# Two layers of attention and feed-forward on eight cores: folded keys, later group chunks, and score halves issued as a pair

## The chip, the cores and the metric

The kernel runs on one Trainium2 chip, as the same program on all 8 cores. Each core owns 4 of 32 batch entries, which are 256 rows of 256 values (2 tiles of 128 rows). The cores don't talk to each other. The metric is the device time in microseconds of the slowest core. A core has five engines with a queue of instructions each: TensorE (PE), VectorE (DVE), ScalarE (ACT), GpSimd (POOL) and SyncE (SP, which here only issues DMAs). An engine runs its queue strictly in the order written; semaphores order the engines among each other.

## The reference

`x` goes through two layers, each an attention over a context of 2048 tokens (or 64 per batch entry) and a feed-forward.

```python
x = x + L0_xattn(layernorm(x), ctx)   # q, k, v rounded to 8 bits, softmax over all 2048 tokens,
                                      # probabilities rounded to 255 levels, 16 heads of 16
x = x + L0_ffn(layernorm(x))          # ternary w1, w2, w3 from tanh(w / mean|w|);
                                      # h = silu(w1 rmsnorm(x)) * (w2 rmsnorm(x)), inputs rounded to 8 bits
x = x + L1_xattn(layernorm(x), ctx)   # latent attention: q_c = x W_dq, kv_c = kv W_kvc
#   score = (q_c W_uq) . (kv_c W_uk) + rope(q_c W_qr) . rope(kv_c W_kr), 16 heads, keys of the own entry, masked
x = x + L1_ffn(layernorm(x))          # weights ternary per group of 64, silu(gate) * up, rms_norm, projection
```

## The kernel before

Each stage is one block; all engines end a block before the next begins. In the order of time:

**`l0_keys_values`** (0 to 69 us). SP loads the inputs one behind another (lines 310 to 322). PE keeps itself busy with 24 small products (L892) until the first tokens are there, then makes keys in four groups of four tiles (`keys(g)`, L342), queries between them, and values. DVE rounds a group to 8 bits (L562 to L569); ACT and POOL cut it into three bf16 parts (L442, L446, L527, L529); PE transposes 20 tiles (`turn`, L394) into three banks that DVE and ACT empty alternately (`move_tiles`, L579, L457). ACT also makes the tanh of three weight matrices (`cut_weights`, L468), and the values are rounded (L509, L626 to L630) and transposed (L406, L634).

**`l0_attention`** (69 to 167 us). 32 head-and-tile iterations. PE makes 2048 scores per row in two halves of 1024 (`score(n, c)`, L967) into three slots; DVE scales each half and takes its minimum (L1021), with a small bias (L1026) behind the two; ACT takes the exponential into bytes (L1050); PE transposes the bytes in pairs (`turn`, L977) into one bank, from which ACT, or DVE every third time, moves them (L943, L941); POOL spreads them (L1089); PE weighs the values (`weigh`, L991). PE's order in an iteration is `score(n,0)`, `turn(n-3)`, `score(n,1)`, `weigh(n-5)`.

**`l0_project_ffn`** (167 to 214 us). Output projection (L1344, L1349), norm, rounding, two ternary products (L1374), silu (L1194), the gain products `hg` (L1284) and their maxima (L1286) on DVE, rounding, the third product (L1403), and the compressed queries `qc` of the second layer (from `xc`, L1311, by L1411, L1418). Beside it PE folds weights of the second layer (`fold_queries` L855, `fold_values` L871), and POOL makes chunks of the ternary group weights: `make_groups` is `round_groups` (L674 to L677) and `detour` (L684, L685), six chunks of 128x1024 in the whole kernel. A chunk is then transposed by PE (`turn_groups`, L700) and moved by ACT (`move_groups`, L708, L711). `keep_warm` (L892) is a product whose result nobody reads.

**`l1_attention_ffn`** (214 to 277 us). PE makes the rotated part (L1688, two products of 256 columns to each of eight steps) and the plain part (L1692) of the queries; DVE turns the first (L1559), ACT copies the second (L1492). Scores of each of four entries are 16 pairs of small products (L1704, L1705). DVE masks and takes maxima, ACT exponentials (L1498), POOL subtracts and divides (L1669, L1676), PE transposes, weighs and projects; then the feed-forward: PE `gate_up(0..3)` (L1744), `turn_h` (L1755), `project_h` (L1762) and a closing norm on DVE (L111 to L115, L1640). POOL makes chunks 3 to 5 around this, and `turn_h` waits for all six to be moved.

## Time and profile before

| | us |
|---|---|
| median of 3 runs | 278.3 (275.54 to 278.65) |
| the profiled execution | 279.24 |
| its span, the slowest core (core 7) | 277.4 |
| spans of the eight cores | 269.2 to 277.4 |
| busy DVE, PE, ACT, POOL | 219.5, 209.9, 174.0, 164.4 |
| granted clock of PE, core 7 and core 5 (269.2 us) | 0.920, 0.957 |

The profile is of one execution. Around the span of the slowest core lie another 1.84 us. All rows below are of core 7. In a timeline a row may stand for several instructions of the same form ("x8"), with the time from the first's start to the last's end; what stands in brackets is how long the engine had stood idle before it and who released it.

### The profile page before, as it was taken

How to read it: one execution, taken by the hardware profiler on the slowest of the kernel's cores; microseconds unless marked ns; L12 is line 12 of the kernel's file. 1: busy time of each engine (PE TensorE's matmuls, PEld its weight loads, DVE VectorE, ACT ScalarE, POOL GpSimd, SP SyncE). 2: the span in 40 equal slices, each digit the busy share in tenths (PEclk: the TensorE clock that was granted, in tenths of full speed). 3: DMA queues.
4: the chain of work that ended last, by engine and by line, in shares of the span. 5: the costliest groups of instructions: out<-in, count | busy, mean ns of one | idle time of the engine just before them, and what ended most of it. 6: DMA issues, size and time to landing. Idle time of an engine off the chain costs nothing. (4 is left out here: it accounts for less than half of the span.)

```text
span 277.4 us, 5030 instructions; the slowest of 8 cores (269.2 to 277.4 us)
## 1 busy us (share of the span) xinstructions
PE 209.9 (76%) x1945; PEld 142.1 (51%) x1945; DVE 219.5 (79%) x445; ACT 174.0 (63%) x207; POOL 164.4 (59%) x115
## 2 busy tenths in 40 slices
PE   3589998847767678667657598845658999798795
PEld 3365675546234445445334465622435889464374
DVE  1668489794898999999999977759987548947685
ACT  3306858887699999999999954485512053445410
POOL 7006445500437788888887668769294995798000
PEclk9999899977897989999999977998795799999999
DMA  3998000000499960000000002000000000000001
GB/s 83 300 326 272 5 1 0 2 0 0 88 173 268 238 237 13 2 0 2 0 2 1 4 2 99 14 0 2 0 0 4 0 0 5 0 0 2 0 0 38
DMA packets 9908, 15.15 MB, mean 55 GB/s; under 512 B 1341, under 2 KB 7549, under 8 KB 9662
## 3 DMA queue, kind: packets, MB, share of 16 engines
q1 hardware_dynamic: 7550, 13.28, 16.4%
q0 software_dynamic: 2336, 1.57, 4.1%
q8 instruction: 15, 0.25, 0.4%
q14 instruction: 7, 0.06, 0.1%
HBM read 16.16 MB, written 0.26 MB: 59 GB/s over the span
## 5 line engine op out<-in xcount | busy, mean ns | idle before, releaser
L1021 DVE TENSOR_SCALAR_CACHE_REDUCE neg_scores<-ps_s,neg_q_step 128x1024 f32<-128x1024 f32 x64 | 80.2, 1278 | 3.5 <-PE ps_s L967 3.5
L1089 POOL TENSOR_SCALAR probsT<-words 128x2048 bf16<-128x2048 uint8 x31 | 58.5, 1897 | 22.4 <-ACT words L943 11.9
L1050 ACT ACTIVATE probs<-neg_scores,exp_bias 128x2048 uint8<-128x2048 f32 x32 | 63.9, 1999 | 3.5 <-DVE exp_bias L1026 3.4
L967 PE MATMUL ps_s<-kT,qT 128*128 128x512 bf16 x128 | 41.0, 411 | 3.1 <-DVE neg_scores L1021 1.6
L977 PE MATMUL ps_w<-ident,probs 128*128 128x128 bf16 x244 | 19.8, 226 | 23.8 <-DVE words L941 13.7
L977 PEld LDWEIGHTS ps_w<-ident,probs 128*128 128x128 bf16 x244 | 15.5, 101 | 36.8 <-issue 33.4
L991 PEld LDWEIGHTS ps_o<-v_int,probsT 128*128 128x128 bf16 x512 | 17.4, 98 | 11.1 <-POOL probsT L1089 2.8
L527 POOL TENSOR_TENSOR rest<-kf,parts 128x1024 f32<-128x1024 f32 x4 | 8.5, 2131 | 24.5 <-ACT parts L442 24.5
L342 PE MATMUL ps_k<-w_qkv,condT 128*128 128x256 f32 x64 | 18.6, 427 | 5.2 <-DMA condT<-in_condT 5.0
L943 ACT ACTIVATE words<-ps_w 128x1024 uint16<-128x1024 uint16 x20 | 20.4, 1018 | 2.9 <-PE ps_w L977 2.9
L674 POOL TENSOR_TENSOR g_hat<-g_w,g_inv 128x1024 bf16<-128x1024 bf16 x6 | 11.4, 1900 | 16.5 <-issue 9.4
L991 PE MATMUL ps_o<-v_int,probsT 128*128 128x16 bf16 x512 | 17.8, 170 | 3.0 <-POOL probsT L1089 1.5
L342 PEld LDWEIGHTS ps_k<-w_qkv,condT 128*128 128x128 f32 x64 | 12.5, 215 | 9.5 <-issue 7.3
L373 PE MATMUL ps_v<-condT,w_qkv 128*128 128x512 f32 x32 | 15.0, 613 | 0.0
L394 PE MATMUL ps_t<-ident,parts 128*128 128x128 bf16 x128 | 10.1, 249 | 5.5 <-DVE kT L579 4.5
L685 POOL TENSOR_TENSOR g_w<-g_w,g_hat 128x1024 bf16<-128x1024 bf16 x6 | 13.6, 2268 | 0.5
L684 POOL TENSOR_TENSOR g_hat<-g_hat,g_w 128x1024 bf16<-128x1024 bf16 x6 | 13.6, 2264 | 0.4
L967 PEld LDWEIGHTS ps_s<-kT,qT 128*128 128x128 bf16 x128 | 9.5, 101 | 7.0 <-DVE neg_scores L1021 3.8
L394 PEld LDWEIGHTS ps_t<-ident,parts 128*128 128x128 bf16 x128 | 9.3, 114 | 6.8 <-DVE kT L579 4.8
L562 DVE TENSOR_REDUCE ps_small<-ps_k 128x64 f32<-128x1024 f32 x4 | 4.9, 1230 | 9.2 <-PE ps_k L329 9.2
L529 POOL TENSOR_TENSOR parts<-rest,parts 128x1024 bf16<-128x1024 f32 x4 | 8.5, 2130 | 5.7 <-ACT parts L446 5.7
L1492 ACT ACTIVATE a_qn<-ps_aq 128x512 f32<-128x512 f32 x4 | 2.4, 598 | 14.9 <-PE ps_aq L1692 14.9
(296 smaller groups left out, 515.3 us busy)
## 6 DMA issues: line engine op xcount, KB each, us to landing
w_o<-in_W_oH SPq DMA_DIRECT2D x1, 2048.0 KB, 21.9
condT<-in_condT SPq DMA_DIRECT2D x3, 512.0 KB, 7.8
w<-in_L_ffn_w1T SPq DMA_DIRECT2D x1, 1024.0 KB, 11.1
w<-in_L_ffn_w2T SPq DMA_DIRECT2D x1, 1024.0 KB, 13.7
w<-in_L_ffn_w3T SPq DMA_DIRECT2D x1, 1024.0 KB, 17.2
g_w<-in_L_ffn_w_gate_up POOLq DMA_DIRECT2D x1, 1024.0 KB, 14.5
uqT<-in_W_uqT SPq DMA_DIRECT2D x1, 768.0 KB, 7.8
wqr<-in_W_qr_twice SPq DMA_DIRECT2D x1, 768.0 KB, 16.7
```

The costliest lines, as they stand in the source:

```text
L342: pe.matmul(ps_k[:, i, :], condT[:, b, tok], w[:, b, D:2 * D], start=(b == 0), stop=False)
L373: last = pe.matmul(ps_v[n % 2][:], w[:, b, 2 * D + c * P:2 * D + (c + 1) * P], condT[:, b, j * 512:(j + 1) * 512], start=(b == 0), stop=(b ...
L394: last = pe.transpose(ps_t[i % TURNED][:, a, :], rows[:, a, :], k.ident16[:])
L684: link(pool.tensor_tensor(hat, hat, w, ALU.subtract))
L685: pool.tensor_tensor(w, w, hat, ALU.add).then_inc(k.g_made, 1)
L943: eng.activation(to, source, ACT.Copy).then_inc(words_by_act, 1)
L967: last = pe.matmul(ps_s[m % SLOTS][:, j * 512:(j + 1) * 512], k.qT[:, t, h % 2, h // 2, :], k.kT[:, h // 2, cols], start=True, stop=True)
L977: last = pe.transpose(to, rows[:, b * P:(b + 1) * P], k.ident16[:])
L991: last = pe.matmul(k.ps_o[:, n * HD0:(n + 1) * HD0], probsT[:, n % BUFS, b, r, :], k.v_int[:, b, r, h * HD0:(h + 1) * HD0], start=(b + r = ...
L1021: vec.tensor_scalar(neg[:, n % NEGS, c * HALF:(c + 1) * HALF], ps_s[m % SLOTS][:], k.neg_q_step[:, t, h:h + 1], None, ALU.mult, ALU.min, a ...
L1050: act.activation(probs[:, n % BUFS, :], neg[:, n % NEGS, :], ACT.Exp, bias=bias[:, n % BUFS:n % BUFS + 1], scale=-1.0, accum_out=k.expsum[ ...
L1089: pool.tensor_scalar(probsT[:, n % BUFS], flat(words[:, n % WORD_BUFS]).bitcast(U8).rearrange("p (b n r) -> p b r n", r=2, n=P), 1.0, 0.0, ...
```

## The change

The work is the same but for one product that is made in another order: the folded query weights are now multiplied with the latent keys (`fold_keys`, `move_keys`: 16 products of 96x256 and 8 copies in `l0_project_ffn`), so that in the last stage the plain part of the scores is two products of 512 columns for each entry (`score_latent`), and the plain part of the queries and its copies are gone. The other edits move steps: two context DMAs go to ACT's queue, ScalarE takes 8 tile moves in place of 10, the gain vectors are loaded a stage earlier and copied into PSUM by ACT, the `hg` products go from DVE to POOL in halves, `xc` goes from DVE to ACT, the chunk steps on POOL come later, and both score halves stand together. The semaphores of POOL's chains are merged into one counter. The diff, cut to its core and with its indentation shortened:

```diff
+    sp.dma_start(w[:, :, D:2 * D], k.ins["W_k"]).then_inc(wk_loaded, DMA)
-    sp.dma_start(w[:, :, D:2 * D], k.ins["W_k"]).then_inc(wk_loaded, DMA)
-    for sem, cols in ((cond_half_loaded, slice(0, GTOK // 2)), (cond_loaded[0], slice(GTOK // 2, GTOK))):
-        sp.dma_start(condT[:, :, cols], context[:, :, cols]).then_inc(sem, DMA)
...
-    keep_warm(pe, ps_v[0][:, 0:P], k.ident16[:], k.ident16[:], 24)
+    keep_warm(pe, ps_v[0][:], k.ident16[:], k.ident16[:].unsqueeze(1).to_broadcast([P, 4, P]), 18)
...
+TILES_BY_ACT = (1, 3, 5, 7, 9, 11, 13, 17)
-        for i in range(first + 1, end, 2):
+        for i in (m for m in TILES_BY_ACT if first <= m < end):
...
+    context = k.ins["condT"].rearrange("(b p) n -> p b n", p=P)
+    for sem, cols in ((cond_half_loaded, slice(0, GTOK // 2)), (cond_loaded[0], slice(GTOK // 2, GTOK))):
+        act.dma_start(condT[:, :, cols], context[:, :, cols]).then_inc(sem, DMA)
...
+    cut_weights(1)
     high(2)
...
-    cut_weights(1)
+    move_group(2)
-    move_group(2)
+    cut_weights(2)
-    cut_weights(2)
...
+    largest_values(0)
-    largest_values(0)
...
+    first = GROUP_TILES[2]
+    move_tiles(first, first + 1)
...
+    move_tiles(first + 1, first + 3)
+    vec.tensor_scalar(vT[:, 1, :], vT[:, 1, :], vinv[:, 1:2], ROUNDER, ALU.mult, ALU.add).then_inc(v_by_vec, 1)
+    move_tiles(first + 3, first + 5)
...
-    move_group(2)
+    move_tiles(first + 5, first + 7)
-    move_group(3)
+    move_tiles(first + 7, first + 8)
...
-def round_groups(k, pool, n):
+def ternary_groups(k, pool, n):
...
+def scale_groups(k, pool, n):
     link(pool.tensor_tensor(hat, hat, k.g_scale[:, n].unsqueeze(2).to_broadcast([P, NGR, GROUP]), ALU.mult))
...
-    for h in range(H1 // 2):
-        last = pe.matmul(to[:, h, :], k.uqT[:, j * (H1 // 2) + h, :], k.ukT[:, j * (H1 // 2) + h, :], start=True, stop=True)
+    for n in range(H1 // 2):
+        p, r = divmod(n, 2)
+        h = j * (H1 // 2) + n
+        last = pe.matmul(to[r * KVC:(r + 1) * KVC, p, :], k.ukT[:, h, :], k.uqT[:, h, :], start=True, stop=True)
...
+def fold_keys(k, pe, a, to):
+    for i in range(2):
+        for r in range(2):
+    half = slice(r * KVC, (r + 1) * KVC)
+    last = pe.matmul(to[r][0:QC, i, :], k.wqk[half, 2 * a + i, :], k.kvT[half, r, :], start=True, stop=True)
...
+def move_keys(k, act, a, source):
+    act.wait_ge(k.kk_made, a + 1)
+    for r in range(2):
+        last = act.activation(k.kk[:, r, 2 * a:2 * a + 2, :], source[r][0:QC], ACT.Copy)
...
         if n < N0:
             score(n, 0)
+            score(n, 1)
         if 3 <= n < N0 + 3:
             turn(n - 3)
-        if n < N0:
-            score(n, 1)
...
+    def centre(t):
+        act.wait_ge(mean_ready, t + 1)
+        act.activation(flat(xc[:, t]), k.x[:, t, :], ACT.Identity, bias=minus_mean[:, t:t + 1]).then_inc(centred, 1)
...
+    act.wait_ge(k.gains_loaded, 2 * DMA)
+    act.wait_ge(rows_ready, NT)
+    act.activation(ps_gains, k.gains[:], ACT.Copy).then_inc(gains_ready, 1)
     root(0)
-    for a in range(EARLY_FOLDS):
-        move_folded(k, act, a, ps_vo[a % 2])
+    move_queries(k, act, 0, ps_qk[0])
     round_rows(0)
+    move_queries(k, act, 1, ps_qk[1])
+    move_rows(0)
     root(1)
-    move_rows(0)
...
     silu(0)
+    move_folded(k, act, 0, ps_vo[0])
+    silu(1)
     round_rows(1)
-    silu(1)
+    move_folded(k, act, 1, ps_vo[1])
     move_rows(1)
-    square(0)
     silu(2)
     silu(3)
+    act.activation(k.unused[:], k.ones[:, 0:1], ACT.Sqrt)
+    square(0)
...
+    act.wait_ge(hg_ready, 2 * NT)
+    act.activation(h8[:], hg[:, 1], ACT.Copy, scale=hinv[:, 1:2]).then_inc(h8_ready, 1)
-    act.wait_ge(hg_ready, NT)
-    act.activation(h8[:], hg[:, 1], ACT.Copy, scale=hinv[:, 1:2]).then_inc(h8_ready, 1)
...
+    move_keys(k, act, 0, ps_kk[KEYS_TO[0]])
+    move_keys(k, act, 1, ps_kk[KEYS_TO[1]])
+    for t in range(NT):
+        centre(t)
+    move_keys(k, act, 2, ps_kk[KEYS_TO[2]])
+    move_keys(k, act, 3, ps_kk[KEYS_TO[3]])
...
-    group_sums(k, vec, 2, 4)
-    group_scales(k, vec, 2, 4)
...
-                                      norm["mv"][:, t, 0:1], gains[:], ALU.subtract, ALU.mult))
+                                      norm["mv"][:, t, 0:1], ps_gains, ALU.subtract, ALU.mult))
...
-    vec.wait_ge(gains_loaded, 3 * DMA)
     attended(0)
+    vec.wait_ge(gains_ready, 1)
...
-        vec.wait_ge(h_ready, 2 * t + 2)
-        vec.tensor_tensor(hg[:, t], flat(h[:, t]), gain3[:], ALU.mult).then_inc(hg_ready, 1)
-        link(vec.tensor_reduce(hmax[:, t:t + 1], hg[:, t], AX.X, ALU.max, apply_absolute_value=True))
+            if n == 1:
+                group_sums(k, vec, 2, 4)
+                group_scales(k, vec, 2, 4)
+    for t in range(NT):
+        for j in range(2):
+            vec.wait_ge(hg_ready, 2 * t + j + 1)
+            link(vec.tensor_reduce(hmax2[:, t, j:j + 1], hg[:, t, j * N2:(j + 1) * N2], AX.X, ALU.max, apply_absolute_value=True))
+        link(vec.tensor_scalar(hmax[:, cols[t]], hmax2[:, t, 0:1], hmax2[:, t, 1:2], None, ALU.max))
...
-    group_sums(k, vec, 4, 5)
...
-        vec.tensor_scalar(flat(xc[:, t]), k.x[:, t, :], k.norm2["mv"][:, t, 0:1], None, ALU.subtract).then_inc(centred, 1)
+        vec.tensor_scalar(minus_mean[:, cols[t]], k.norm2["mv"][:, t, 0:1], -1.0, None, ALU.mult).then_inc(mean_ready, 1)
...
+    def gain(n):
+        t, j = divmod(n, 2)
+        pool.wait_ge(h_ready, n + 1)
+        pool.tensor_tensor(hg[:, t, j * N2:(j + 1) * N2], h[:, t, j], gain3[:, j * N2:(j + 1) * N2], ALU.mult).then_inc(hg_ready, 1)
-    pool.wait_ge(level_ready, 2 * NT)
-    make_groups(k, pool, 1)
+    ternary_groups(k, pool, 1)
+    gain(0)
+    gain(1)
+    scale_groups(k, pool, 1)
+    gain(2)
+    gain(3)
     pool.wait_ge(h16_ready, NT)
-    make_groups(k, pool, 2)
+    detour(k, pool, 1)
+    round_groups(k, pool, 2)
...
-    warm(6)
+    warm(3)
...
+    keep_warm(pe, ps_h[2][:, 0], k.ident16[:], k.tern[:, 0, 0:512], 3)
...
         fold_queries(k, pe, j, ps_qk[j])
-    for a in range(EARLY_FOLDS):
-        fold_values(k, pe, a, ps_vo[a % 2])
...
+    fold_values(k, pe, 0, ps_vo[0])
     turn_rows(0)
+    fold_values(k, pe, 1, ps_vo[1])
...
-    pe.wait_ge(k.vo_moved, FOLDS)
+    pe.wait_ge(k.qk_moved, 2)
+    fold_keys(k, pe, 0, ps_kk[KEYS_TO[0]])
     pe.wait_ge(hinv_ready, 1)
-    keep_warm(pe, k.ps_o[:], k.ident16[:], k.tern[:, 0, 0:512], 6)
+    keep_warm(pe, k.ps_o[:], k.ident16[:], k.tern[:, 0, 0:512], 4)
...
+    pe.wait_ge(k.vo_moved, FOLDS)
...
-    pe.wait_ge(k.g_moved, 1)
-    warm(6)
+    pe.wait_ge(k.kk_moved, 1)
+    fold_keys(k, pe, 1, ps_kk[KEYS_TO[1]])
+    pe.wait_ge(added, NT)
+    fold_keys(k, pe, 2, ps_kk[KEYS_TO[2]])
+    pe.wait_ge(k.kk_moved, 2)
...
-    warm(4)
+    pe.wait_ge(k.kk_moved, 3)
+    fold_keys(k, pe, 3, ps_kk[KEYS_TO[3]])
...
-    for g in range(G):
-        act.wait_ge(q_made, 3 * g + 3)
-        act.activation(qn[:, 2 * g:2 * (g + 1), :], ps_q[2][:], ACT.Copy).then_inc(nope_ready, 1)
-        if g == 1:
-            move_groups(k, act, 2, ps_g4[0])
+    act.activation(k.unused[:], k.ones[:, 0:1], ACT.Exp)
+    move_groups(k, act, 2, ps_g4[0])
...
-    move_groups(k, act, 3, ps_g4[1])
...
+    move_groups(k, act, 3, ps_g4[2])
-    move_groups(k, act, 5, ps_g4[3])
+    silu(2)
+    move_groups(k, act, 4, ps_g4[1])
+    silu(3)
+    move_groups(k, act, 5, ps_g4[1])
...
-    group_sums(k, vec, NR - 1, NR)
-    group_scales(k, vec, NR - 1, NR)
+    group_sums(k, vec, 4, NR)
+    group_scales(k, vec, 4, NR)
...
-            vec.wait_ge(probs_ready, BO - 1)
-            vec.tensor_tensor(probs[:, b], ex[:, b], total[:, b].unsqueeze(2).to_broadcast([P, HP, S]), ALU.mult).then_inc(probs_ready, 1)
...
-    make_groups(k, pool, 3)
-    round_groups(k, pool, 4)
+    detour(k, pool, 2)
+    round_groups(k, pool, 3)
...
-    for b in range(BO - 1):
+    for b in range(BO):
...
-    detour(k, pool, 4)
+    detour(k, pool, 3)
+    make_groups(k, pool, 4)
...
-        if g == 1:
-            turn_groups(k, pe, 2, ps_g4[0])
...
-        need(pe, nope_ready, g)
-            last = pe.matmul(ps_q[2][:, j, :], k.wqk[:, 4 * g + 2 * j:4 * g + 2 * j + 2, :].rearrange("p h c -> p (h c)"), k.qc[:],
...
+    def score_latent(b):
+        keys = slice(b * S, (b + 1) * S)
+        if b == 2:
+            pe.wait_ge(rope_ready, 2 * G)
+        for r in range(2):
+            pe.matmul(ps_s[b][r * S:(r + 1) * S], k.qc[:, keys], k.kk[:, r, :, keys], start=True, stop=False)
...
-            to = ps_s[b][r * S:(r + 1) * S, p, :]
-            pe.matmul(to, qr[:, h, keys], k.kT1[:, keys], start=True, stop=False)
-            last = pe.matmul(to, qn[:, p, keys], k.kvT[:, r, keys], start=False, stop=True)
+            last = pe.matmul(ps_s[b][r * S:(r + 1) * S, p, :], qr[:, h, keys], k.kT1[:, keys], start=False, stop=(p == HP - 1))
...
+    score_latent(0)
+    score_latent(1)
     for b in range(BO):
+        if b >= 2:
+            score_latent(b)
-        if b == 1:
-            turn_groups(k, pe, 3, ps_g4[1])
+    turn_groups(k, pe, 2, ps_g4[0])
...
-    turn_groups(k, pe, 4, ps_g4[2])
+    turn_groups(k, pe, 3, ps_g4[2])
-    turn_groups(k, pe, 5, ps_g4[3])
-    for n in range(2, 2 * NT):
-        gate_up(n)
-        turn_h(n - 1)
+    gate_up(2)
+    turn_groups(k, pe, 4, ps_g4[1])
+    turn_h(1)
+    gate_up(3)
+    pe.wait_ge(hT_ready, 2)
+    turn_groups(k, pe, 5, ps_g4[1])
+    turn_h(2)
+    pe.wait_ge(k.g_moved, NR)
```

## Rows read from the trace of the kernel before

**Rows 1.** the page's first line, and its chain that ended last (section 4)

```profile
span 277.4 us, 5030 instructions; the slowest of 8 cores (269.2 to 277.4 us)
...
PE 12%; POOL 6%; DVE 3%; issue 1%; ACT 1%; POOLq 0%
```

**Rows 2.** busy time by stretch: us; PE, PEld, DVE, ACT, POOL busy (instructions); clock, DMA share, GB/s

```profile
110.00:140.00 30.00, 20.18 (x300) 12.33 (x296) 30.00 (x60) 28.80 (x30) 25.63 (x18) 1.00 0.00 1
...
213.80:227.30 13.50, 13.46 (x56) 11.18 (x56) 7.69 (x12) 2.71 (x4) 12.90 (x8) 0.81 0.00 1
...
227.30:235.60 8.30, 8.30 (x264) 8.09 (x264) 5.72 (x10) 4.06 (x5) 5.27 (x6) 1.00 0.01 4
```

**Rows 3.** timeline of the start: start us, us, engine line operation [idle before <-releaser]; DMA list

```profile
4.17 1.09 SPq L314 DMA_DIRECT2D condT<-in_condT  x2
...
6.43 0.75 DVE L140 BATCH_NORM_STATS2 stats_ln<-x 128x6 f32<-128x256 f32 x2 [0.20 <-DMA x<-in_x]
...
w_qkv<-in_W_k SPq DMA_DIRECT2D x1, 256.0 KB, 5.5
...
10.33 2.04 PE L342 MATMUL ps_k<-w_qkv,condT 128*128 128x256 f32 x4 [5.04 <-DMA condT<-in_condT]
...
16.34 1.23 DVE L562 TENSOR_REDUCE ps_small<-ps_k 128x64 f32<-128x1024 f32 x1 [4.46 <-PE ps_k L329]
```

**Rows 4.** timeline, the end of the keys and values stage

```profile
55.45 2.00 ACT L468 ACTIVATE tern<-w,w_inv 128x2048 int8<-128x2048 f32 x1
...
57.35 2.09 ACT L509 ACTIVATE vT<-vT,consts,vinv 128x2048 f32<-128x2048 f32 x1
...
66.75 1.50 DVE L634 COPY v_int<-ps_v 128x1024 bf16<-128x1024 bf16 x2 [0.71 <-PE ps_v L406]
```

**Rows 5.** waits of the attention (us in total, times, longest), of 82:111, and timeline

```profile
DVE neg_scores L1021 <- PE ps_s L967: 3.5, 5, 1.8
...
DVE neg_scores L1021 <- PE ps_s L967: 1.1, 3, 0.5
...
120.42 0.61 PE L977 MATMUL ps_w<-ident,probs 128*128 128x128 bf16 x8 [1.57 <-DVE words L941]
```

**Rows 6.** timeline of the first layer's projection and feed-forward

```profile
167.48 2.59 PE L892 MATMUL ps_ft<-tern,ident 128*128 128x512 bf16 x6 [0.33 <-PEq L958]
...
171.85 1.99 PE L1349 MATMUL ps_fh<-wp,attn_cols 128*128 128x256 f32 x8 [0.93 <-ACT attn_cols L1173]
...
174.33 0.42 DVE L1247 TENSOR_TENSOR x<-ps_fh,x 128x256 f32<-128x256 f32 x1 [2.01 <-DMA gain<-in_L_ffn_g]
...
176.47 2.89 PE L871 MATMUL ps_fh<-w_o,uvT 128*64 128x256 f32 x24
...
181.80 0.69 ACT L1188 ACTIVATE f_qT<-ps_ft,consts 128x512 bf16<-128x512 f32 x1 [0.71 <-PE ps_ft L1361]
...
186.97 2.90 DVE L1284 TENSOR_TENSOR f_hg<-f_h,gain 128x1024 f32<-128x1024 f32 x1
...
196.42 0.33 DVE L1288 TENSOR_SCALAR f_hstep<-f_hmax,f_hfloor 128x1 f32<-128x1 f32 x2
...
204.35 3.40 DVE L1311 TENSOR_SCALAR f_xc<-x,mv_ln 128x256 f32<-128x256 f32 x2
...
205.48 2.12 POOL L684 TENSOR_TENSOR g_hat<-g_hat,g_w 128x1024 bf16<-128x1024 bf16 x1
```

**Rows 7.** timeline of the last stage, and its last fence line from the chain of waits

```profile
213.84 3.75 PE L1688 MATMUL ps_aq<-qc,wqr 96*128 96x256 f32 x8 [0.76 <-PEq L1167]
...
222.07 1.89 PE L1688 MATMUL ps_aq<-qc,wqr 96*128 96x256 f32 x8
...
240.15 2.12 POOL L684 TENSOR_TENSOR g_hat<-g_hat,g_w 128x1024 bf16<-128x1024 bf16 x1
...
253.29 2.18 POOL L685 TENSOR_TENSOR g_w<-g_w,g_hat 128x1024 bf16<-128x1024 bf16 x1
...
267.13 3.46 PE ps_ax L1762 x16
```

117 lines of the change are left out of this document (68 added, 49 removed).

## The prediction

> **What bounds the kernel now.** I read the page's first line and chain of waits first, then the windows by stage, then timelines where the diff touches. The chain covers only the last stage, and there it is PE and then POOL [rows 1]; the four blocks before are serial, since all engines meet between blocks, so time saved inside one arrives in full at the next. In the attention DVE is busy 30.00 of 30 us, ACT 28.80, PE 20.18 [rows 2]: DVE is the bound. The last stage begins with 13.5 us in which PE is busy 13.46 [rows 2]; later POOL's chunk work from 240.15 to about 255.5 holds PE [rows 7]. The sum is made against the profiled execution: 279.24 us for a span of 277.4. The median of the runs, 278.3, lies 0.9 lower, and I carry that over.
>
> **Start, −3.0.** Before, context waits behind three DMAs on SP, issued at 4.17, and PE starts keys at 10.33; the first four records took 2.04, at PE's lower level (1.2 GHz), against 8 records of as many columns in 1.89 at the upper one [rows 3, 7]. Now ACT issues the context first, W_k goes ahead of x, and the 18 filling products have 512 columns (0.43 each at the lower level, by 2.59 for 6 [rows 6]), so PE has no pause and should be at its upper level: four tiles take 4 us, not 16.3 − 10.3 = 6, with a start near 8.5. But DVE has the norm ahead of the keys. It started with x at 6.43 and ended at 16.34 − 4.46 = 11.88 [rows 3]. With x behind W_k it arrives between 7 and 9 (W_k, issued just before 4.17, took 5.5 [rows 3]); I take 8.0, the middle, so DVE takes the keys at 13.5, 2.8 earlier. The queries on PE now wait for this norm, and I leave 2.0 of the gain for what follows. `largest_values(0)` falls into DVE's wait for the third group and costs nothing; if that wait is gone it costs about 1.2, a pass like L562. At the end, ACT's tanh of 2.00 at 55.45 held the rounding (57.35) [rows 4]; it now stands where ACT waited for transposes, and its cover is PE's key products. DVE takes two of ACT's tile moves (0.7 each) before the values: net −1.0. Bounds −1 and −5.5. The Trainium skill ("Trainium Kernel Development and Optimization", Key Constraints) says that issuing DMAs from several engines only saves the sequencer's issue time; by that alone the start gives about −1.6, and the sum would be 1.4 smaller. No row here has two queues loading at once.
>
> **Attention, −0.7.** The pair changes no work. `score(n,1)` needs the slot of `score(n-1,0)`, which DVE has read long before `turn(n-3)` can go: at 120.42 the turn waited 1.57 for DVE's move of the words, and `score(n,1)` stood behind it [rows 5]. Now the score goes first, and the turn waits for the same words, so it is not later; in the other two of three iterations both halves are done when the words' bank is free. What can be won is DVE's wait for PE: 3.5 in all, of which 1.8 is the stage's first score and stays, and 1.1 lies in 82 to 111 [rows 5]. I take 0.7 of the 1.7; bounds −1.7 and +1.5 (PE at its lower level: two scores of 0.86 stand ahead of a turn for which ACT waits).
>
> **First layer's feed-forward, −6.3.** `warm(6)` took 2.59 and the transposes stood behind it; 3 remain: −1.3, and the products of 171.85 begin about 171.1 behind the three new ones [rows 6]. DVE started at 174.33, released by the gain DMA after 2.01 [rows 6]; those now come a stage early, and DVE starts when the first product is there, 1.0 after 171.1: −2.2. If the gain copy on ACT (0.6) were late, that would be next; it has 0.8 to spare. ACT then no longer does two copies and three (0.6 each) ahead of the rounding: `move_rows(0)` ends at 178.2 rather than 182.5 [rows 6], of which DVE sees 3.9, as silu needs its table first. The `hg` products leave DVE: 2.90 and about as much again [rows 6]. POOL makes each half in 1.0 (half of its 2.12 for 1024 [rows 6]) and is behind DVE by one; DVE has 3.5 of chunk sums put between, in a wait. L1288 came at 196.42 [rows 6]; now 191.2: −5.2. From there all is as before until `xc`: DVE's two took 3.40 up to 207.7, just when POOL's op of 205.48 ended [rows 6]. They go to ACT (0.9 in all). Ahead of them on ACT stand two pairs of key copies and a chunk copy (3.0), which start 5 earlier: centring ends near 201.0; ahead of `xcT` stands another pair, 1.0. Thus −6.3 at the copy of `xcT`. PE's `fold_keys` is four products of 256 columns in two halves of the array: 2.89 / 12 = 0.24 each, if halves run beside each other as the L871 products of half width do, 0.47 if they don't (3.75 / 8) [rows 6, 7]; I take 1.0 for four, since the form is built alike. One lies between `qc` and its transposes, in place of four warm products (1.9). The stage ends 6.3 earlier, at 207.5; bounds −4.0 and −8.0.
>
> The rule that speaks against this: the Trainium skill ("SBUF — State Buffer", Who interferes with whom) says that a DVE operation in a two-port mode, or with two SBUF inputs against a reading GpSimd one, blocks fully behind it. The rows of 204.35 and 205.48 agree, for a scalar form. DVE's tiny `minus_mean` is of that form.
>
> **Last stage, +1.4.** Plain queries go: four times two products, 0.86 per pair and twice that once: −4.3 of the 13.5 [rows 2, 7]. But DVE first sums two chunks (3.3, one more than before), and PE's third step waits for it: the rotated part ends about 9.1 after the stage starts, not 13.5. Scores: 8.3 for four entries in 256 records [rows 2]; half the records stay, and each entry gets two 512-column products, 0.96 as a pair by the 0.24. So the first entry is scored 12 after the start (before 15.5), the last 17 (before 22). **A new wait:** `move_groups(2)` stands ahead of `exp(0)` in ACT's queue, and its transposes stand behind all scores on PE. So no exponential starts before 17 + 0.6 + 1.0 = 18.6 after the start; queued behind are all of ACT, and DVE's divisions and POOL's wait for them. The last division ends near 27.0, at 234.5; before, POOL was done with the third at 240.15 [rows 7]. From there POOL has `detour(3)` and two whole chunks: one detour and one chunk took 253.29 + 2.2 − 240.15 = 15.3 [rows 7], a chunk 10.6, so 25.9: 260.4. Before it had 15.3. Then a turn and a copy (1.6), and `project_h(0)` at 262.0; it was at 267.13, with 10.3 to the end of the span [rows 7]. PE's own way there, counted with the old steps from the earlier start, arrives at about 261, so POOL decides by 1 us. End 272.3: −5.1 from these two stages, i.e. the last stage is 1.2 to 1.4 longer than it was.
>
> **Sum:** −3.0 − 0.7 − 6.3 + 1.3 = −8.7; 279.24 − 8.7 = 270.5, and against the median 269.6. I say 269.8.
>
> **Rivals.** (A) POOL's tail eats the gain. Every us of DVE or POOL blocking after the last division counts in full. For: DVE's 3.40 [rows 6]; against: 15.3 for three halves of such work, with the closing norm beside it [rows 7]. By the lock rule (the page above) this is where it would bite: 20% slower chunks are 25.9 × 0.2 = 5.2, giving 275. Chance 0.17. (B) The loads bring nothing, since x is late and the queries wait: start 0, and the halves of `fold_keys` and `score_latent` run one after another, 1.0 + 3.4 more: 269.8 + 3 + 4 = 277. Chance 0.08. (C) Slower: the turn comes too late. ACT has 1.2 to spare in 30 us [rows 2], 0.11 a head; if `score(n,1)`, waiting for DVE, holds the turn beyond that, each head pays. From 0.44 + 0.11 us a head on (14.2 / 32 for 284) the kernel is over 2% slower; with 0.6 it is 269.8 + 0.5 × 32 = 286. For: PE is in order and blocks; against: the 1.57 wait of the turn [rows 5]. Chance 0.05. (D) The pair does nothing, as DVE never waited: 270.5, inside the forecast. (E) PE stays at its lower level less in the last stage than on this core (the cores spread from 269.2 to 277.4 [rows 1]): up to 5 more, 265; inside the range.
>
> **Numbers.** Forecast 0.70. A run of this kernel can tell about 2% (5.6 us) from nothing: faster below 272.7. Bounds added up are wider (−18 to +2); not all fall one way. From 262.5 (E and an early x) to 277 (A and B) leaves out 0.1 on either side. Faster 0.70, same 0.24 (A, B and the forecast's upper edge), slower 0.06.
>
> **What would show it.** Keys begin before 9 at the upper level; DVE's L1021 idle falls under 2.5; the attention keeps its length; the first layer's feed-forward block is about 6 shorter; ACT's `exp(0)` stands behind a chunk copy; the chain of the end runs over POOL's last chunk. Wrong if the attention grows, if chunks take over 11.5, or if DVE waits for x.

## The result: no gain, 280.0 us where 269.8 was forecast

Run beside each other, the changed kernel took 279.99 us (median of 4, 278.85 to 281.3) and the kernel before 277.41 (median of 4, 275.54 to 278.65). The ratio is 1.010, with a 95% interval of 1.0051 to 1.015. That is about 1% slower, outside the forecast range of 262.5 to 277. Times here and below are medians of all runs, while ratios and intervals leave out the runs in which a group of cores was slowed at a lower granted clock, so that the two need not divide exactly.

The first line of the page after, and its chain that ended last (shares of the span by engine, then by line):

```profile
span 278.1 us, 4818 instructions; the slowest of 8 cores (274.0 to 278.1 us)
...
PE 14%; DVE 7%; ACT 3%; POOL 1%; issue 1%; ACTq 0%; DVEq 0%
PE ps_aq L1777 3%; PE ps_aq L1831 2%; PE ps_as L1812 1%; PE ps_ax L1850 1%; DVE g_inv L680 1%; ACT wguT L744 1%; DVE g_scale L688 1%; PE ps_as L1793 1%; PE ps_as L1785 1%; PE ps_aq L1793 1%; PE ps_as L1831 1%; PE ps_aq L1785 1%; PE ps_ax L1807 1%; PE ps_ao L1807 1%; DVE tmp_ln L125 1%
```

There are 212 instructions fewer than in [rows 1], yet the longest core went from 277.4 to 278.1 us. POOL had 6% of the chain and now has 1%. At its head stand the rotated queries (L1777), and the chunk sums and scales of DVE (L680, L688) are new in it.

To find the stage, I read eleven markers from the timelines of all eight cores and took their means (us from the start of the span). They are: DVE's first work on `x`; its first maximum of the keys; the first scaled score; the reciprocal that ends the attention; the first rotated product of the last stage; the end of DVE's turning; the first exponential; the end of POOL's last probabilities; the end of POOL's last chunk; `project_h(0)`; and the end of DVE's last update of `x`.

| | x | keys | attention | ffn | last stage | turned | exp | probs | chunk | project | end |
|---|---|---|---|---|---|---|---|---|---|---|---|
| before | 6.6 | 16.4 | 70.3 | 166.9 | 211.2 | 223.3 | 227.7 | 236.2 | 251.5 | 263.0 | 271.3 |
| after | 10.8 | 16.4 | 71.2 | 167.1 | 205.5 | 220.3 | 228.4 | 237.8 | 263.4 | 265.8 | 274.2 |
| loads back (1) | 6.3 | 13.9 | 66.7 | 162.8 | 201.1 | 215.8 | 223.9 | 233.3 | 258.9 | 262.2 | 271.3 |
| x first (2) | 8.6 | 15.5 | 68.6 | 164.6 | 203.0 | 217.7 | 225.8 | 235.1 | 260.8 | 263.1 | 271.5 |
| load order alone (3) | 10.6 | 16.3 | 69.4 | 166.3 | 211.9 | 223.6 | 228.0 | 236.5 | 251.8 | 263.3 | 271.6 |
| sums late (4) | 10.8 | 16.4 | 71.1 | 167.0 | 205.4 | 213.9 | 222.0 | 231.4 | 257.1 | 259.6 | 268.0 |
| pause filled (5) | 10.4 | 16.0 | 70.3 | 166.6 | 204.9 | 217.1 | 225.2 | 234.6 | 260.2 | 262.8 | 271.2 |
| exponential first (6) | 10.7 | 16.3 | 70.0 | 166.4 | 204.9 | 219.1 | 223.4 | 233.1 | 258.7 | 261.0 | 269.4 |
| pair alone (7) | 6.3 | 16.7 | 68.2 | 164.8 | 210.0 | 221.5 | 226.0 | 234.5 | 249.7 | 261.2 | 269.5 |
| 1, 4 and 6 together (8) | 6.6 | 14.1 | 66.7 | 162.6 | 201.1 | 209.7 | 213.9 | 223.4 | 249.1 | 251.1 | 259.5 |
| (8), chunk 3 early (9) | 6.5 | 14.4 | 66.8 | 163.6 | 202.1 | 210.6 | 215.4 | 225.5 | 248.9 | 253.0 | 261.4 |
| (8), no pair (10) | 6.4 | 14.4 | 67.0 | 163.8 | 202.2 | 210.7 | 215.0 | 224.6 | 250.2 | 252.4 | 260.8 |

From before to after, the start went from 70.3 to 71.2 (+0.9), the attention from 96.6 to 95.9 (−0.7), and the first layer's projection and feed-forward from 44.3 to 38.4 (−5.9). The last stage, to the end marker, went from 60.1 to 68.7 (+8.6). It gave back more than the stage before it had won. Each row of the table is one execution, and such markers vary by themselves: `before` and (7) have the same start, and their attention begins at 70.3 and 68.2.

**The start.** These are rows of the timeline of after, core 3 (start us, us, engine line operation, idle before and its releaser), and its list of DMAs (KB, median us from issue to landing):

```profile
2.53 0.97 ACTq L488 DMA_DIRECT2D condT<-in_condT  x2
3.69 0.57 SPq L325 DMA_DIRECT2D x<-in_x  x1
...
8.89 1.03 PE L353 MATMUL ps_k<-w_qkv,condT 128*128 128x256 f32 x4
...
10.61 0.75 DVE L151 BATCH_NORM_STATS2 stats_ln<-x 128x6 f32<-128x256 f32 x2 [3.71 <-DMA x<-in_x]
11.39 0.68 DVE L623 TENSOR_TENSOR bias_parts<-bias_rest,bias_mid 1x512 bf16<-1x512 f32 x1
...
12.13 0.28 PE L340 MATMUL ps_k<-bias_parts,ones 65*128 65x256 bf16 x1 [2.22 <-DVE bias_parts L623]
...
15.97 1.22 DVE L581 TENSOR_REDUCE ps_small<-ps_k 128x64 f32<-128x1024 f32 x1
...
condT<-in_condT ACTq DMA_DIRECT2D x2, 256.0 KB, 4.2
w_qkv<-in_W_k SPq DMA_DIRECT2D x1, 256.0 KB, 5.4
x<-in_x SPq DMA_DIRECT2D x1, 256.0 KB, 6.9
```

PE begins the keys at 8.89, and four records take 1.03, where they took 2.04 in [rows 3]. But `x`, issued at 3.69, lands 6.9 later, at 10.6. DVE's norm ends at about 16.0, and the keys' maximum comes at 15.97, hardly before the 16.34 of [rows 3]. PE did not keep its lead either. The third part of the bias (L623) stands behind the statistics of `x` in DVE's queue, so the late `x` holds PE too, for 2.22 us.

**The last stage.** The timeline of after, core 3, from the start of the stage:

```profile
206.90 1.96 PE L1777 MATMUL ps_aq<-qc,wqr 96*128 96x256 f32 x8 [1.08 <-PEq L1232]
212.49 8.91 PE L1777 MATMUL ps_aq<-qc,wqr 96*128 96x256 f32 x24 [3.63 <-DVE a_qr L1654]
221.33 1.94 PE L1785 MATMUL ps_as<-kk,qc 96*64 96x512 f32 x8
...
207.00 2.29 DVE L680 TENSOR_REDUCE g_inv<-g_w 128x32 f32<-128x2048 bf16 x1 [0.71 <-PEq L1232]
209.32 1.92 DVE L688 TENSOR_SCALAR g_scale<-g_inv 128x32 bf16<-128x32 f32 x1
211.27 0.17 DVE L689 TENSOR_SCALAR g_scale<-g_scale 128x32 bf16<-128x32 bf16 x1
211.54 0.35 DVE L690 RECIPROCAL g_inv<-g_scale 128x32 f32<-128x32 bf16 x1
211.81 1.22 DVE L1654 TENSOR_TENSOR a_qr<-ps_aq,q_tab 128x512 f32<-128x512 f32 x2
...
209.08 2.11 POOL L721 TENSOR_TENSOR g_w<-g_w,g_hat 128x1024 bf16<-128x1024 bf16 x1
```

The trace has two records for each f32 product, so the 16 rotated products are 32 records. PE does 8 of them and then waits 3.63 us, as DVE sums the chunks first. The sums and scales take from 207.00 to 211.9. One of them, on 128x32 values, takes 1.92 us, where the next takes 0.17; it begins while POOL's L721 runs and ends at 211.24, as that one does at 211.19. After the pause PE's 24 records take 8.91, 0.37 each, while the first 8 took 0.24 each.

The windows of the same core show it from the other side (us; busy PE, PEld, DVE, ACT, POOL with instructions; clock, DMA share, GB/s):

```profile
206.00:221.40 15.40, 10.87 (x34) 8.23 (x36) 9.61 (x12) 2.08 (x4) 10.20 (x7) 0.78 0.00 1
208.86:212.49 3.63, 0.00 (x1) 0.00 (x0) 3.46 (x6) 0.00 (x0) 3.47 (x3) 0.98 0.00 0
212.49:215.00 2.51, 2.51 (x6) 2.06 (x7) 0.94 (x2) 0.00 (x0) 2.34 (x3) 0.50 0.00 0
221.40:240.00 18.60, 13.51 (x165) 7.93 (x164) 10.60 (x19) 5.07 (x9) 6.60 (x7) 0.82 0.00 1
240.00:278.00 38.00, 31.68 (x168) 21.68 (x168) 22.05 (x66) 11.89 (x20) 24.17 (x14) 0.99 0.02 7
```

From 206 us on the granted clock was 0.78, then 0.82, and 0.99 only from 240 on; PE had been idle for 4.7 us of the first stretch. Inside it the clock was 0.98 during the pause and 0.50, the lower level, right behind it. In [rows 2] it was 0.81 with PE busy nearly throughout. The first exponentials, the tail of POOL and the start of `project_h(0)`:

```profile
229.32 1.02 ACT L744 ACTIVATE wguT<-ps_ap 128x1024 bf16<-128x1024 bf16 x1 [20.96 <-PE ps_ap L736]
230.24 1.14 ACT L1593 ACTIVATE a_ex<-a_sm 128x512 f32<-128x512 f32 x2
...
239.57 2.12 POOL L720 TENSOR_TENSOR g_hat<-g_hat,g_w 128x1024 bf16<-128x1024 bf16 x1
...
263.11 2.12 POOL L721 TENSOR_TENSOR g_w<-g_w,g_hat 128x1024 bf16<-128x1024 bf16 x1
...
265.78 0.61 PE L736 MATMUL ps_ao<-ident,g_w 128*128 128x128 bf16 x8
...
267.55 3.72 PE L1850 MATMUL ps_ax<-wpT,h_hT 128*128 128x256 f32 x16 [0.71 <-ACT wpT L747]
```

POOL's tail is 265.2 − 239.6 = 25.7 us. PE turns the last chunk at 265.78 without having waited, as its own products end then. On this core POOL and PE arrive together, and the chain that ended last runs over PE.

### The profile page after: what moved, and what is told of

It is laid out like the page before. It is cut to its first block and busy times, and to the rows that moved or that the text cites. A ratio compares the mean times of both kernels' runs of the same rounds, so it can differ in the third digit from the quotient of the medians.

```text
span 278.1 us, 4818 instructions; the slowest of 8 cores (274.0 to 278.1 us)
## 1 busy us (share of the span) xinstructions
PE 212.9 (77%) x1831; PEld 133.0 (48%) x1831; DVE 211.7 (76%) x444; ACT 174.2 (63%) x214; POOL 168.8 (61%) x120
## 5 line engine op out<-in xcount | busy, mean ns | idle before, releaser
L1079 DVE TENSOR_SCALAR_CACHE_REDUCE neg_scores<-ps_s,neg_q_step 128x1024 f32<-128x1024 f32 x64 | 80.2, 1278 | 2.2 <-PE ps_s L1026 2.2
L1147 POOL TENSOR_SCALAR probsT<-words 128x2048 bf16<-128x2048 uint8 x31 | 58.5, 1897 | 21.1 <-ACT words L1002 12.1
L1026 PE MATMUL ps_s<-kT,qT 128*128 128x512 bf16 x128 | 38.3, 408 | 5.3 <-DVE neg_scores L1079 4.1
L1050 PEld LDWEIGHTS ps_o<-v_int,probsT 128*128 128x128 bf16 x512 | 16.1, 97 | 4.8 <-POOL probsT L1147 2.6
L353 PE MATMUL ps_k<-w_qkv,condT 128*128 128x256 f32 x64 | 17.0, 397 | 0.1
L720 POOL TENSOR_TENSOR g_hat<-g_hat,g_w 128x1024 bf16<-128x1024 bf16 x6 | 12.7, 2122 | 5.2 <-DVE f_h L1379 4.1
L1777 PE MATMUL ps_aq<-qc,wqr 96*128 96x256 f32 x32 | 10.9, 511 | 4.7 <-DVE a_qr L1654 3.6
L744 ACT ACTIVATE wguT<-ps_ap 128x1024 bf16<-128x1024 bf16 x1 | 1.0, 1024 | 21.0 <-PE ps_ap L736 21.0
L353 PEld LDWEIGHTS ps_k<-w_qkv,condT 128*128 128x128 f32 x64 | 11.6, 202 | 3.8 <-issue 1.5
L721 POOL TENSOR_TENSOR g_w<-g_w,g_hat 128x1024 bf16<-128x1024 bf16 x6 | 12.8, 2134 | 0.5
L409 PE MATMUL ps_t<-ident,parts 128*128 128x128 bf16 x128 | 8.6, 219 | 4.2 <-DVE kT L598 2.9
L707 POOL TENSOR_TENSOR g_hat<-g_hat,g_scale 128x1024 bf16<-128x1024 bf16 x6 | 11.4, 1903 | 0.4
## 6 DMA issues: line engine op xcount, KB each, us to landing
uqT<-in_W_uqT SPq DMA_DIRECT2D x1, 768.0 KB, 10.7
```

Of the source, the lines that this page charges most:

```text
L353: pe.matmul(ps_k[:, i, :], condT[:, b, tok], w[:, b, D:2 * D], start=(b == 0), stop=False)
L720: link(pool.tensor_tensor(hat, hat, w, ALU.subtract))
L721: pool.tensor_tensor(w, w, hat, ALU.add).then_inc(k.g_made, 1)
L1026: last = pe.matmul(ps_s[m % SLOTS][:, j * 512:(j + 1) * 512], k.qT[:, t, h % 2, h // 2, :], k.kT[:, h // 2, cols], start=True, stop=True)
L1050: last = pe.matmul(k.ps_o[:, n * HD0:(n + 1) * HD0], probsT[:, n % BUFS, b, r, :], k.v_int[:, b, r, h * HD0:(h + 1) * HD0], start=(b + r = ...
L1079: vec.tensor_scalar(neg[:, n % NEGS, c * HALF:(c + 1) * HALF], ps_s[m % SLOTS][:], k.neg_q_step[:, t, h:h + 1], None, ALU.mult, ALU.min, a ...
```

## The experiments

Each ran beside the kernel before; ratios are to that one. The changed kernel has 1.010.

**Experiment 1: the loads in the old order.** Everything else of the change stays.

```diff
-            for sem, cols in (...):                        # ACT's queue
-                act.dma_start(condT[:, :, cols], context[:, :, cols]).then_inc(sem, DMA)
-            sp.dma_start(... "W_k" ...)
-            sp.dma_start(k.x[:] ...)
+            sp.dma_start(k.x[:] ...)
+            sp.dma_start(... "W_k" ...)
+            for sem, cols in (...):
+                sp.dma_start(condT[:, :, cols], context[:, :, cols]).then_inc(sem, DMA)
```

> The changed kernel, with only the order of the first loads put back (SP: bias, x, W_k, then the two context halves; none on ACT's queue). Theory: the start lost because x landed at 10.8 on the mean of the cores instead of 6.6, and DVE has the norm ahead of the keys. Then x's statistics start at 6.6 again, the first key maximum (16.4 on the mean) comes near 14.5 to 15, since PE stays warm by the 18 wide products and is bound by the context at 10.3 plus 4, and the attention starts near 69 instead of 71.2; the whole is 2 to 2.5 us shorter than the changed kernel, about 277.5. Rival (the start lost elsewhere, by the tile moves and the new order at the end of the stage): the attention still starts at 71 or later, and the time stays near 280.

Measured: 277.45 us, ratio 0.9989 (0.9946 to 1.0032). `x` is there at 6.38 and DVE now waits for PE, not for the load. Timeline, core 2:

```profile
6.38 0.74 DVE L151 BATCH_NORM_STATS2 stats_ln<-x 128x6 f32<-128x256 f32 x2
...
15.02 1.23 DVE L580 TENSOR_REDUCE ps_small<-ps_k 128x64 f32<-128x1024 f32 x1 [3.19 <-PE ps_k L342]
...
10.84 1.10 PE L355 MATMUL ps_k<-w_qkv,condT 128*128 128x256 f32 x4 [2.60 <-DMA condT<-in_condT]
...
x<-in_x SPq DMA_DIRECT2D x1, 256.0 KB, 2.9
```

The attention begins at 66.7 instead of 71.2. The two kernels with the old start have 70.3 and 68.2, so the other edits of the start are worth 1.5 to 3.6 us (forecast 3.0), and the load order, at 4.5 us, cost all of it. Of the 4.5 us that `attention` comes earlier than in the changed kernel only 2.9 arrive at the end; 1.5 are lost in the last stage (`project_h(0)` comes 61.1 after the stage's start instead of 60.3, and the rest takes 9.1 instead of 8.4), on cores whose granted clocks are 0.89 to 0.94. What takes the clock down there is not shown.

**Experiment 2: only `x` ahead of `W_k`,** context still from ACT.

```diff
-            sp.dma_start(... "W_k" ...)
             sp.dma_start(k.x[:] ...)
+            sp.dma_start(... "W_k" ...)
```

> The changed kernel, with x put back ahead of W_k on SP's queue, but the two context halves still issued by ACT. It tells which of the two moves made x late. Theory: most of it is the context, which now runs on a second queue from the start and shares the DMA engines with x: x's statistics then start near 9, the attention near 70. Rival (the one place behind W_k does it): x is back at 6.5 to 7 and the attention starts near 67, as with all loads back.

Measured: 278.44 us, ratio 1.0041 (1.0001 to 1.0082). On core 4 `x` lands 5.4 after its issue and `W_k` 7.9 after (5.4 on core 3 of the changed kernel), and now PE waits for that one:

```profile
11.49 1.90 PE L353 MATMUL ps_k<-w_qkv,condT 128*128 128x256 f32 x4 [2.06 <-DMA w_qkv<-in_W_k]
...
x<-in_x SPq DMA_DIRECT2D x1, 256.0 KB, 5.4
w_qkv<-in_W_k SPq DMA_DIRECT2D x1, 256.0 KB, 7.9
```

After this pause four records take 1.90, the time of the lower level (2.04 in [rows 3]). The attention begins at 68.6: `x` ahead of `W_k` gives back 2.6 of the 4.5 us, and the other 1.9 stay lost while the context loads beside the two.

**Experiment 3: the kernel before with the load order and the longer filling products alone.**

```diff
-            sp.dma_start(k.x[:] ...)
             sp.dma_start(... "W_k" ...)
-            for sem, cols in (...):
-                sp.dma_start(condT[:, :, cols], context[:, :, cols]).then_inc(sem, DMA)
+            sp.dma_start(k.x[:] ...)
...
+            for sem, cols in (...):                        # ACT's queue
+                act.dma_start(condT[:, :, cols], context[:, :, cols]).then_inc(sem, DMA)
...
-            keep_warm(pe, ps_v[0][:, 0:P], k.ident16[:], k.ident16[:], 24)
+            keep_warm(pe, ps_v[0][:], k.ident16[:], k.ident16[:].unsqueeze(1).to_broadcast([P, 4, P]), 18)
```

> The kernel before with only the new head of the start: context halves on ACT's queue, W_k ahead of x, and 18 wide filling products in place of 24 narrow ones. Theory (the loads cost what the warm PE gives): statistics of x at 10.8, first key maximum at 16.4 like before, then the queries later on PE, and the attention begins 1 to 2 us later than 70.3; the time is 1 to 2 above before. Rival (the tile moves and tanh order at the end of the start cost it): the attention begins at 70.3 or earlier.

Measured: 277.94 us, ratio 1.0051 (1.001 to 1.0092). `x` is at 10.6, so its delay comes from the load order and from no other edit. The keys' maximum is at 16.3, as before (16.4): in the old kernel PE came as late as this norm, and for the first keys the order changes nothing. The expected delay of the attention by 1 to 2 us didn't come: it begins at 69.4, between the 70.3 and 68.2 of the two kernels with the old start. In the whole time 0.5% is lost.

**Experiment 4: DVE's sums of chunks 4 and 5 behind its last division** instead of ahead of the turning.

```diff
-            group_sums(k, vec, 4, NR)
-            group_scales(k, vec, 4, NR)
             for n in range(2 * G):
...
                 divide(b)
+            group_sums(k, vec, 4, NR)
+            group_scales(k, vec, 4, NR)
```

> The changed kernel, with DVE's sums and scales of chunks 4 and 5 moved from the head of the last stage to behind the last division, where DVE waits 6.6 us for PE. Theory: at the head they hold the rotated part of the queries, PE waits 3.6 us for them and then makes its next 24 records at its lower level (8.9 us, at the upper one 5.2). Then the rotated part ends about 9 after the stage's start and not 14.8, everything behind moves by 5, POOL's last chunk too: about 275. Rival (POOL's two chunks at the end set the time, and the wait in front has other cover): the division ends earlier but the end moves less than 1 us. Second rival (PE's level in the last stage is set by something else than its wait): the wait goes, 3.6 us or less are won, and the 24 records still take 8.9.

Measured: 274.18 us, ratio 0.987 (0.9809 to 0.9931), the largest single effect. Timeline, core 2:

```profile
205.38 7.78 PE L1777 MATMUL ps_aq<-qc,wqr 96*128 96x256 f32 x32 [1.08 <-PEq L1232]
...
230.17 2.25 DVE L680 TENSOR_REDUCE g_inv<-g_w 128x32 f32<-128x2048 bf16 x1
232.46 1.03 DVE L688 TENSOR_SCALAR g_scale<-g_inv 128x32 bf16<-128x32 f32 x1
```

All 32 records take 7.78 without a pause, 0.24 each. The turning ends 8.5 after the stage's start, not 14.8; everything behind keeps its distance, and the end comes 6.2 earlier. The sums now lie beside POOL's last division and its detour and cost nothing. The kernel before had one chunk's sums at the same head of the stage, and PE was busy for 13.46 of 13.5 us there [rows 2]: the plain queries were its cover. The change took this cover away and gave DVE a second chunk.

**Experiment 5: PE's pause filled** with 14 products of 512 columns, whose result nobody reads; the wait for DVE stays.

```diff
                 for m in range(2):
+                    if g == 1 and m == 0:
+                        keep_warm(pe, ps_o0[:], k.ident16[:], k.wguT[:, 0, 0:512], 14)
                     need(pe, rope_ready, 2 * g + m - 1)
```

> The changed kernel, with 14 products of 512 columns whose result nobody reads put into PE's wait ahead of its third rotated step in the last stage (3.0 us at the upper level). It separates the wait from the level: DVE's sums stay where they are. Theory (level lost by the wait): the third to eighth step are made at the upper level, about 5.2 to 5.5 us instead of 8.9, and the end moves by 3 to 3.5: about 276.5. Rival (level not tied to the wait): the steps still take 8.9 us and the time stays at 280.

Measured: 279.49 us, ratio 1.0076 (1.003 to 1.0123). Timeline, core 7:

```profile
209.12 3.19 PE L951 MATMUL ps_ao<-wguT,ident 128*128 128x512 bf16 x14
212.93 5.82 PE L1779 MATMUL ps_aq<-qc,wqr 96*128 96x256 f32 x24 [0.62 <-DVE a_qr L1654]
```

The 24 records take 5.82 instead of 8.91. This splits the 6.3 us of experiment 4: the turning ends at 12.2 after the stage's start, so 2.6 was PE's lower level behind the pause, and 3.7 the wait for the sums themselves. In the whole time little of the 2.6 is seen: the end marker comes 3.0 earlier, 0.6 of it there when the stage began, but the intervals of this kernel and the changed one overlap.

**Experiment 6: the first exponentials ahead of the chunk copy on ACT.**

```diff
-            move_groups(k, act, 2, ps_g4[0])
...
             exp(0)
             exp(1)
+            move_groups(k, act, 2, ps_g4[0])
```

> The changed kernel, with ACT's copy of chunk 2 behind exp(0) and exp(1) instead of ahead of them. Theory: exp(0) waits for all scores and a chunk turn only because of its place in the queue (6.0 us after the first mask, 2.2 before the change), so exp(0) comes 3.8 earlier and the last division about 3 earlier; with POOL's 25.6 us of chunks behind it the end moves by the same 2.5 to 3: about 277. Rival (PE, not POOL, sets the end: its own chain passes the turn_probs, whose bank the chunk copy must free first): the last division moves, the end by less than 1.

Measured: 276.71 us, ratio 0.9968 (0.9932 to 1.0004). Timeline of ACT, core 7:

```profile
226.18 0.63 ACT L1592 ACTIVATE a_ex<-a_sm 128x512 f32<-128x512 f32 x1 [18.09 <-DVE a_sm L1666]
228.68 0.63 ACT L1592 ACTIVATE a_ex<-a_sm 128x512 f32<-128x512 f32 x1 [1.87 <-POOL a_sm L1759]
229.22 1.00 ACT L744 ACTIVATE wguT<-ps_ap 128x1024 bf16<-128x1024 bf16 x1
```

The first exponential comes 4.3 behind the turning, not 8.1, and the last probabilities 14.0, not 17.5. The end comes 4.8 earlier; 3.5 of it is this, 0.6 was there when the stage began, and 0.6 came up in the turning.

**Experiment 7: the pair alone in the kernel before.**

```diff
                 if n < N0:
                     score(n, 0)
+                    score(n, 1)
                 if 3 <= n < N0 + 3:
                     turn(n - 3)
-                if n < N0:
-                    score(n, 1)
```

> The kernel before with one edit: both score halves of an iteration stand together ahead of the turn. Theory: DVE is the bound of the attention, so the pair only takes away part of the 1.7 us in which DVE waited for PE inside the stage; from the first scaled scores to the next stage's first operation it takes 95.9 instead of 96.6 on the mean of the cores, as in the whole change, and the time is 0.5 to 1 us below before, within what can be told. Rival (the turn comes later behind the second half and ACT pays): the attention is longer than 96.6 and DVE's L1021 waits longer for PE. Second rival (the 0.7 came from another edit): 96.6 as before.

Measured: 276.82 us, ratio 0.9981 (0.9944 to 1.0019). The attention takes 96.6, as before: the second rival came true.

**Experiment 8: 1, 4 and 6 together,** by the same three diffs.

> The changed kernel with the three repairs together: loads in the old order on SP, DVE's sums of chunks 4 and 5 behind the last division, ACT's copy of chunk 2 behind exp(1). Theory: the three lie in a row and add up: 4.5 before the attention, 6.2 in the rotated part, 3 to 3.5 at the exponentials, each followed by work that it holds, POOL's chunks at the end too: 280 - 14 = 266, with up to 3 given back if PE's granted clock falls as with the loads alone (0.89 to 0.94 there): 266 to 269. Rival (POOL or PE at the end take the gains up, so that they don't add): 271 or more.

Measured: **265.79 us** (264.93 to 268.37), ratio **0.9621** (0.956 to 0.9681), with granted clocks of 0.94 to 0.967. It beats both kernels. The three single ratios are below 1.010 by 0.011, 0.023 and 0.013, in sum 0.047; together they give 0.048. Within the intervals, about 0.005 each, the three faults add up. Now POOL's last chunk decides the end (core 0):

```profile
250.62 0.61 PE L735 MATMUL ps_ao<-ident,g_w 128*128 128x128 bf16 x8 [1.63 <-POOL g_w L720]
```

**Experiment 9: the same, with chunk 3 finished before POOL's shifts,** as POOL stood idle for 3.70 there.

```diff
             detour(k, pool, 2)
-            round_groups(k, pool, 3)
+            make_groups(k, pool, 3)
...
-            detour(k, pool, 3)
             make_groups(k, pool, 4)
```

> On top of the version with the old loads, the late sums and the exponential ahead of the chunk copy (265.8 us, 0.962 of before): POOL makes the last two operations of chunk 3 (2.13 + 2.15 us and gaps, 4.3 in all) before its shifts, where it stood idle for 3.70 us, and not after its last division. If POOL's chunks still set the end alone, the last chunk is made 4.3 - 0.6 = 3.7 us earlier, near 245.4, and the end comes 3.7 us earlier (time ratio near 0.949). If PE's own work (its twelve products up to 249.0 in that run's trace) is next in line, the turn of the last chunk moves only from 250.6 to 249.0 and the end by 1.6 us (ratio near 0.956, about 264.2 us). If the first exponential waits for the shifts that now stand behind chunk 3, by more than 1 us, nothing is left of it (0.962).

Measured: 266.93 us, ratio 0.962 (0.9579 to 0.9661), no gain. Timeline of core 0:

```profile
216.79 2.46 POOL L720 TENSOR_TENSOR g_w<-g_w,g_hat 128x1024 bf16<-128x1024 bf16 x1
219.33 1.04 POOL L1758 TENSOR_TENSOR a_sm<-a_sm,a_top 128x512 f32<-128x512 f32 x1
...
229.32 1.90 POOL L697 TENSOR_TENSOR g_hat<-g_w,g_inv 128x1024 bf16<-128x1024 bf16 x1 [2.01 <-DVE g_inv L689]
```

Behind the divisions POOL now waits 2.01 for the sums that stand behind DVE's last division. The means, each from the stage's start and beside those of experiment 8: last probabilities 23.4 (22.3), since the first shift follows chunk 3 without a pause and comes late; last chunk 46.8 (48.0), so POOL does gain 1.2; but `project_h(0)` at 50.9 (50.0). PE reaches the last chunk later than POOL, held by the later probabilities. It is a mixture of the second and the third expected case: the cover of 3.70 was too short for 4.3, and PE was next in line.

**Experiment 10: experiment 8 without the pair.**

```diff
                 if n < N0:
                     score(n, 0)
-                    score(n, 1)
                 if 3 <= n < N0 + 3:
                     turn(n - 3)
+                if n < N0:
+                    score(n, 1)
```

> The same version, but in the attention PE again has score, turn, score for each row, as before. If the pair is worth the 0.7 us of the prediction, the stretch from the first scaled score to the reciprocal of the shares is 96.6 us instead of 95.9 and the time about 0.7 us longer (ratio 0.965 instead of 0.962). If the pair does nothing (rival D; the pair put alone into the kernel before left this stretch at 96.6), it stays within 0.2 of 95.9. If the pair costs something that other edits hid, it falls below 95.7.

Measured: 267.53 us, ratio 0.9625 (0.9586 to 0.9664); attention 96.8. Experiment 9, whose attention differs from this one by the pair alone, has 96.8 as well, and its ratio is 0.962. The time shows no effect of the pair. Core by core more is to be seen: of the 24 attention stretches of the three kernels without it (before, 3, 10), 13 last over 97.0 us, the longest 99.2. Of the 72 of the nine kernels with it 3 do, and the longest is 97.8. The means are 96.8 and 96.2.

The length goes with PE's granted clock over the stretch, and in another way with the pair than without it. Without it the cores at 0.91 or less took 97.9 to 99.2 and those at 0.97 or more 95.4 to 95.5. With it the 15 cores at 0.91 took 95.6 to 96.4, and those at 0.96 took 96.0 to 96.6. So on cores with a low clock the kernels with the pair are shorter, on cores with a high one longer, and the means of two kernels depend on which cores they drew. None of the traces shows whether the clock makes the length or the length the clock; in experiments 7 and 9 the longest, 97.2 and 97.8, stood at 0.93 and 0.94.

The costliest groups of the page (line engine op, count | busy us, mean ns | idle before, releaser) show the same in DVE's wait ahead of its scaling; here experiment 10 on its slowest core, where the stretch took 98.4, then the changed kernel:

```profile
L1079 DVE TENSOR_SCALAR_CACHE_REDUCE neg_scores<-ps_s,neg_q_step 128x1024 f32<-128x1024 f32 x64 | 80.3, 1278 | 4.1 <-PE ps_s L1025 4.0
```

```profile
L1079 DVE TENSOR_SCALAR_CACHE_REDUCE neg_scores<-ps_s,neg_q_step 128x1024 f32<-128x1024 f32 x64 | 80.2, 1278 | 2.2 <-PE ps_s L1026 2.2
```

## Why the prediction was wrong, step by step

**What bounds it, held.** The stages are serial: what one wins or loses arrives at the next. The reading by stage was right, and two of its four terms came out in size.

**Start, −3.0: failed at the arrival of `x`.** The term took 8.0, "the middle" between 7 and 9; the eight cores show 9.8 to 12.1, mean 10.8. With that, 16.3 instead of 13.5 follows by the prediction's own norm of 5.45 us, and the cores show 16.4. Experiments 1, 2 and 3 show the load order to be the cause. The working also missed that DVE's bias part is queued behind the norm's statistics, so that PE's early start is lost too. The keys did begin before 9 at the upper level, as said, but it did not matter. The forecast's own sign of being wrong, "if DVE waits for x", came: 3.71 us. The Trainium skill's rule ("Trainium Kernel Development and Optimization", Key Constraints), that DMAs from several queues share the same engines and only issue time is saved, had the sum 1.4 higher; that was nearer but still too hopeful: the landing of `x` went from 3.4 to 6.9 us. The forecast said that no row had two queues loading at once, and yet took a middle; at +0.9 the term lies outside even its bounds of −1 and −5.5.

**Attention, −0.7: held in size; that the pair made it is not shown.** Between after and before it is −0.7, over all kernels with and without the pair −0.6, and the idle of L1079 is 2.2 (forecast: under 2.5). The two pairings in which the pair is the only difference of the stage (7 against before, 9 against 10) give 0.0, and for the mean of the cores that is what rival D says. What speaks against D are the missing long stretches on cores with a low clock. So the −0.7 may be luck of the clocks. Rival C fell.

**First layer's feed-forward, −6.3: the term held** at −5.9, its steps did not all. In the timeline of after, DVE begins when the first product is there, not when the gain has landed, and the step of `h` is taken at 192.72, where [rows 6] have 196.42:

```profile
172.34 0.42 DVE L1326 TENSOR_TENSOR x<-ps_fh,x 128x256 f32<-128x256 f32 x1 [2.66 <-PE ps_fh L1440]
...
184.65 1.26 DVE L688 TENSOR_SCALAR g_scale<-g_inv 128x32 bf16<-128x32 f32 x1
185.94 1.81 DVE L689 TENSOR_SCALAR g_scale<-g_scale 128x32 bf16<-128x32 bf16 x1
...
192.72 0.34 DVE L1371 TENSOR_SCALAR f_hstep<-f_hmax,f_hfloor 128x1 f32<-128x1 f32 x2
...
183.38 2.49 POOL L1410 TENSOR_TENSOR f_hg<-f_h,gain 128x512 f32<-128x512 f32 x2
185.83 1.89 POOL L707 TENSOR_TENSOR g_hat<-g_hat,g_scale 128x1024 bf16<-128x1024 bf16 x1
```

The chunk's scales took 3.07 here instead of 0.34, each until POOL's operation ended (185.87, 187.72), and used up the pause that the forecast had seen as their cover.

Counted from the reciprocal, in the mean of the cores, the products begin 0.8 earlier than before (forecast 1.3), DVE's first update of `x` 2.5 (2.2), the step of `h` only 2.6 (5.2), and the stage ends 5.9 earlier (6.3). So half of the gain at the step of `h` was missing, and the part behind it, with `xc` on ACT, gave 3.3 where 1.1 was put down. The two misses nearly cancel, which is luck. The forecast also counted from core 7, the slowest, where this stage took 46.4 us and not the mean's 44.3. The folded keys cost what was taken (1.11 for four at 192.76 on core 3, 1.0 forecast; 1.94 for the eight records of two entries' latent scores, 0.96 an entry forecast), so the serial halves of rival B fell.

**Last stage, +1.4: failed, at +8.6.** The failing step is "the rotated part ends about 9.1 after the stage starts": it ended at 14.8.

The further steps, each from the one before it, stood at −1.4 (first exponential), +1.0 (divisions), −0.3 (POOL's tail: 25.6 against 25.9), +0.8 (start of `project_h(0)`) against the forecast, so `project_h(0)` came 5.8 later than the forecast's 54.5 after the stage's start, and 5.7 of that is this one step.

It splits thus: DVE's sums took 4.9 where 3.3 was put down, 1.6, for which the scale operation's 1.92 in place of 0.17 is cause enough; the lower level of PE behind its pause, 2.6 by experiment 5; 1.5 remain. The forecast gives no working for its 9.1: 13.5 − 4.3 is 9.2, with nothing for the wait that it names, and 3.3 of sums with 24 records of 0.24 behind them is 9.1 as well. By this second reading the 1.5 are what it left out: 0.1 before DVE starts, 0.6 of turning before PE is released (211.9 to 212.49), and 0.7 of turning behind PE's last record. The wait was thus known in kind ("PE's third step waits for it") and taken at too little, and the fall of PE's level behind it had no term.

The other 1.5 of the miss (8.6 − 1.3 = 7.3) is in the old stage: in the mean of the cores its `project_h(0)` came 51.8 after the stage's start, and the forecast, from core 7 alone, had 53.3 (267.13 − 213.84 in [rows 7]). Nearly all of this is in the turning, which ended 13.4 after the stage's start on core 7, 11.0 on four other cores, and 12.1 in the mean. Core 7's first 8 records took 3.75 [rows 7]; on those four they took 1.97.

**The wait of `exp(0)` behind the chunk copy** was foreseen and came: 8.1 behind the turning, 9.5 forecast. It was priced 1.4 too dear, and experiment 6 shows that it was avoidable.

**Rivals.** A (POOL's tail stretched by 20%) fell: the tail took 25.6, with 25.9 forecast. But blocking bit on the other side: three scale operations of after began while POOL was busy and ended within 0.05 us of POOL's. The Trainium skill ("SBUF — State Buffer", Who interferes with whom) says that a DVE operation in a two-port mode blocks fully behind a GpSimd operation that was issued first, and these rows agree. The forecast weighed it for `minus_mean`, which took 0.14 to 0.22 us with POOL busy beside it and was not held, and not for the sums, of which it had put more where they hold PE. B's first half (the loads bring nothing) came true and is 3.9 of the miss. E (PE less often at its lower level) didn't come: the granted clocks of the cores were 0.908 to 0.938, and 0.914 to 0.958 before. The sign that the chain of the end runs over POOL's last chunk missed too: POOL has 1% of it, and in the mean `project_h(0)` starts 2.4 us after that chunk. Together: 3.9 + 0.0 + 0.4 + 7.3 = 11.6, the distance from −8.7 to the +2.9 of the end marker.

## What to carry to other kernels

Check a job that is moved against the in-order queue that it joins, and work that is taken away for what it covered: DVE's 4.9 us of sums at the head of a block stopped PE and cost 6.3, with PE's lower level behind the pause, and behind the last division they cost nothing. Put on a second DMA queue only what may delay the first queue's loads without harm. When several edits come together, undo them one by one: here three faults, worth 1.1, 2.3 and 1.3%, hid a gain of 3.8%.

## What the runs showed of the hardware

- Loading two blocks of 256 KB from ACT's queue beside `W_k` and `x`, 256 KB each, on SP's, with `x` second, moved the landing of `x` from 3.4 us after its issue (core 7 of before; 2.8 to 4.0 on the eight cores) to 6.9 (core 3 of after; 6.1 to 8.4). In the old order it was 2.9 again (experiment 1, core 2; 2.6 to 3.6), and as the first of SP's two beside ACT's it was 5.4, with `W_k` then at 7.9 (experiment 2, core 4; 5.1 to 6.4 and 5.8 to 7.9).
- A DVE scale operation of 128x32 values takes 0.17 us, and 1.03 to 1.92 in the rows here when it begins while a POOL operation runs. In the twelve traces 177 of them began with more than 0.2 us of a POOL operation left, and every one ended 0.02 to 0.05 us after it. Scalar operations of 128x1 were not held: 2426 single ones began with more than 0.5 us of a POOL operation left, and the longest took 0.28 us.
- PE's 24 records of 256 columns took 8.91 us behind a pause of 3.63 (granted clock 0.50, the lower level, 1.2 GHz, from 212.49 to 215.00; the later ones were back at the upper) and 5.82 where filling products left 0.62 of it (the upper level, 2.4 GHz).
- Products into the two column halves of the array ran beside each other: the eight latent records of 512-column products took 1.94 us, 0.24 each, as long as a full-width one of a 256-column product took (7.78 / 32).
